# Seams between four stages: the token-half order of the feed-forward groups, their outputs, and who opens the next stage

### What does this kernel compute?

```python
x = x + attention(layernorm(x))      # 16 heads of 16, latent keys of 128, causal softmax
x = x + ffn(layernorm(x))
x = x + delta_rule(layernorm(x))     # convolution of 4 taps, silu, q/k/v/beta/g, chunked recurrence over tokens, Wo
x = x + ffn(layernorm(x))

def ffn(x):                          # a recurrence over the 4 sequences, the same for each of the 1024 token places
    c = broadcast(in_c)
    for xt in x:                     # xt: 1024 x 256
        ft = sigmoid(xt @ wf.T + c @ uf.T + bf)
        it = sigmoid(xt @ wi.T + c @ ui.T + bi)
        gt = tanh(xt @ wc.T + c @ uc.T + bc)
        c = ft * c + it * gt
    return tanh(x @ wo.T + c @ uo.T + bo)   # c is the last one, for all four sequences
```

### Which lines change?

It makes five alterations.

1. Opening: VectorE's conversions of constants and its memsets come behind the first two layer norms. The projections are reordered so that the heads of the first two units are done first, with the stack loads behind them, and ScalarE's second rounding of a projection is put behind its next copy.
2. Feed-forward order: (0,0), (0,1), (1,0), (1,1), (2,0), (3,0), (2,1), (3,1). From the third group on, the gates go by channel half (`mt`) first, and the state is made for each channel half by itself.
3. Feed-forward outputs: all four of the first token half are made inside the last two groups. Those of the second half come behind the stage: the first feed-forward stage's inside slots -3 to 0 of the delta stage, the second one's at the end. VectorE makes all additions to x; the stores of the first token half go first.
4. Delta opening: the layer norm and transposes of its first group, and the loads of its weights, are placed in the feed-forward stage's last group.
5. The feed-forward stages' first layer norms (two in the first, one in the second) and the products for their first biases are placed inside the stage before.

```diff
     def store_sync(self, e, unmet, updated):
-        for g in range(GROUPS):
+        for g in [2 * t + j for j in range(QC) for t in range(B)]:
             for w in unmet(*[updated(i) for i in range(g * TPG, (g + 1) * TPG)]):
                 e.wait_ge(*w)
             e.dma_start(self.io["out"][g * BANK:(g + 1) * BANK, :].rearrange("(i p) c -> p i c", p=P),
                         self.xr[:, g * TPG:(g + 1) * TPG, :]).then_inc(*self.s["out"].did(g))
-        for w in unmet(self.s["out"](GROUPS - 1)):
+        for w in unmet(*[self.s["out"](g) for g in range(GROUPS)]):
             e.wait_ge(*w)
...
-    PROJECTED = tuple((which, mt) for which in range(2) for mt in range(KT))
+    PROJECTED = tuple((which, mt) for mt in range(KT) for which in range(2))
...
-        self.prologue = [("norm", 0), ("norm", 1), ("const", 0), ("const", 1), ("const", 2)] + project(0) + [("norm", 2)]
-        self.prologue += project(1) + [("norm", 3)]
+        first, second = project(0), project(1)
+        self.prologue = [("norm", 0), ("norm", 1), ("const", 0), ("const", 1), ("const", 2)] + first[:4] + second[:2]
+        self.prologue += first[4:6] + second[2:4] + [("norm", 2)] + first[6:] + second[4:] + [("norm", 3)]
...
+        self.during[len(self.steps) - 10].append(("first",))
...
-            sent = [s[f"parts_out{i % 4}"](i) for h in halves for i in range(self.part(2 * b + h, 0, 0), self.part(2 * b + h + 1, 0, 0))]
+            mt = g * HPU * HS // P
+            sent = [s[f"parts_out{i % 4}"](i) for h in halves for i in (self.part(2 * b + h, which, mt) for which in range(2))]
...
-            if item == ("qk", 0, *self.PROJECTED[-1]):
+            if item == ("qk", 0, 1, 0):
                 load(0, (0,))
+            if item == ("qk", 1, 1, 0):
+                load(0, (1,))
             if item == ("qk", 1, *self.PROJECTED[-1]):
-                load(0, (1,))
...
+            if n == len(self.during) - GUESTS:
+                self.guests["gpsimd"](e, unmet, [self.ln.s["turned"](GROUPS - 1, KT - 1)])
...
+        behind = []
+
+        def middle():
+
+            for item in behind:
+                i = self.part(*item[1:])
+                for w in unmet(s["rest"](i)):
+                    e.wait_ge(*w)
+                e.activation(self.parts[i % 4][:, 1, :], self.rest[i % 2][:, :], ACT.Copy).then_inc(*s["mid"].did(i))
+            behind.clear()
...
+                middle()
+                behind.append(item)
+                return
...
-        for st in range(STACKS):
-            e.memset(self.kst[st][self.ROWS:self.ROWS + self.MAX_ROWS, :, :], 1.0).then_inc(*s["k_ones"].did(st))
-        e.memset(bank[7][:, :], 0.0).then_inc(*s["o_zero"].did())
         for item in self.prologue:
             take(item)
-        for items in self.during:
+            if item == ("norm", 1):
+                k.constants_vector(e, unmet)
+                for st in range(STACKS):
+                    e.memset(self.kst[st][self.ROWS:self.ROWS + self.MAX_ROWS, :, :], 1.0).then_inc(*s["k_ones"].did(st))
+                e.memset(bank[7][:, :], 0.0).then_inc(*s["o_zero"].did())
+        for n, items in enumerate(self.during):
+            if n == len(self.during) - GUESTS:
+                self.guests["vector"](e, unmet)
             for item in items:
                 take(item)
...
+    ORDER = ((0, 0), (0, 1), (1, 0), (1, 1), (2, 0), (3, 0), (2, 1), (3, 1))
+    BESIDE = {(GROUPS - 2, 1): 0, (GROUPS - 2, 2): 1, (GROUPS - 1, 0): 2, (GROUPS - 1, 1): 3}
...
+            self.gates = [sb(f"gates{mt}", [P, 3, BANK]) for mt in range(KT)]
             self.state = [sb(f"state{j}", [P, KT, BANK]) for j in range(QC)]
             self.state_parts = [sb(f"state_parts{j}", [P, 2, KT, BANK], F32R) for j in range(QC)]
+            sb("unused", [P, UNUSED])
+            self.cu = [sb(f"cu{j}", [P, TPG, C]) for j in range(QC)]
...
+    @staticmethod
+    def gate_order(p):
+
+        if p < 2:
+            return [(gate, mt) for gate in range(3) for mt in range(KT)]
+        return [(gate, mt) for mt in range(KT) for gate in range(3)]
...
+    def opens(self):
+
+        last = GROUPS - 1
+        return {"buffers": [self.s["hidden_mm"](last - 1, 1)], "features": [self.s["hidden_mm"](last, 1)],
+                "turns": [self.s["xT_lo"](last, KT - 1)], "slots": [self.ln.s["turned"](last, KT - 1)]}
...
+    def ahead_vector(self, e, unmet):
+
+        for p in range(self.ahead):
+            self.ln.vector(e, unmet, p)
+
+    def ahead_gpsimd(self, e, unmet, slots_free):
+
+        for w in unmet(*slots_free):
+            e.wait_ge(*w)
+        for p in range(self.ahead):
+            self.ln.gpsimd(e, unmet, p)
...
+        k, s = self.k, self.s
+        for p in range(self.ahead, 3):
+            self.ln.gpsimd(e, unmet, p)
+        for p in range(GROUPS):
+            if p + 3 < GROUPS:
+                self.ln.gpsimd(e, unmet, p + 3)
+            for mt in range(KT):
+                gs = self.gates[mt]
+                for w in unmet(s["gate"](p, 2, mt)):
+                    e.wait_ge(*w)
+                e.tensor_tensor(gs[:, 1, :], gs[:, 1, :], gs[:, 2, :], ALU.mult).then_inc(*s["fresh"].did(p, mt))
+                if p == GROUPS - 1 and mt == 0 and "gpsimd" in self.guests:
+                    self.guests["gpsimd"](e, unmet)
...
+        for p, (t, j) in enumerate(self.ORDER):
+            x = self.xT[p % 3]
+            for n, (gate, mt) in enumerate(self.gate_order(p)):
+                if p == GROUPS - 2 and n == 3:
+                    state_output(0)
+                out, ms = self.bank["gate", p, gate, mt], slice(mt * P, (mt + 1) * P)
+                for w in unmet(s["xT_lo"](p, KT - 1), s["w_lo"](gate), self.released.get(("gate", p, gate, mt))):
...
+        if "tensor" in self.guests:
+            self.guests["tensor"](e, unmet)
         state_output(1)
...
+                if n == 4 and (p, 1) in self.BESIDE:
+                    output(self.BESIDE[p, 1], 0)
+                if n == 1 and (p, 0) in self.BESIDE:
+                    output(self.BESIDE[p, 0], 0)
+            for w in unmet(s["hidden_mm"](p, 1)):
+                e.wait_ge(*w)
+            rows = self.rows(t, j)
+            e.activation(self.hidden[:, rows.start + 2:rows.stop, :], self.bank["hid", p, 1].rearrange("p (n c) -> p n c", n=2),
+                         ACT.Copy).then_inc(*s["hidden_a"].did(p))
+            if (p, 2) in self.BESIDE:
+                output(self.BESIDE[p, 2], 0)
+            if p + 2 < GROUPS:
+                turn(p + 2)
+
+    def scalar_output(self, e, unmet, t, j):
+        h, s = self.hidden[:, self.rows(t, j), :], self.s
+        for w in unmet(s["sum"](t * QC + j)):
...
+                output(t, 0)
+                if t:
+                    join(t - 1, 0)
+
+        def hidden_out(p):
+            first = self.rows(*self.ORDER[p]).start
+            for w in unmet(s["hidden_mm"](p, 0)):
...
+        for p, (t, j) in enumerate(self.ORDER):
+            if p + 3 < GROUPS:
+                self.ln.vector(e, unmet, p + 3)
+            beside(p, 0)
+            next_state(p, 0)
+            if p == GROUPS - 2:
+                state_output(0)
+            beside(p, 1)
+            if p == GROUPS - 1:
+                join(B - 1, 0)
+                if "vector" in self.guests:
+                    self.guests["vector"](e, unmet)
+            next_state(p, 1)
+            urgent = p == GROUPS - 1 or self.ORDER[p + 1][1] == j
+            if not urgent:
+                hidden_out(p)
             for kt in range(KT):
-                e.tensor_copy(self.state_parts[j][:, 0, kt, :], self.state[j][:, kt, :]).then_inc(*s["state_hi"].did(i, kt))
-                for w in unmet(s["state_hi"](i, kt)):
-                    e.wait_ge(*w)
-                e.tensor_tensor(self.state_parts[j][:, 1, kt, :], self.state[j][:, kt, :], self.state_parts[j][:, 0, kt, :],
-                                ALU.subtract).then_inc(*s["state_lo"].did(i, kt))
-            if i + QC < GROUPS:
-                turn(i + QC)
-        for t in range(2, B):
-            output(t * QC)
-        state_output(1)
-        for t in range(B):
-            output(t * QC + 1)
-        join()
+                split_state(p, kt)
+            if urgent:
+                hidden_out(p)
+            beside(p, 2)
+            if p + 2 < GROUPS:
+                turn(p + 2)
...
+    def vector_end(self, e, unmet, step):
+
+        if step == 0:
+            self.vector_state_output(e, unmet, 1)
+        self.vector_output(e, unmet, step, 1)
+        if step:
+            self.vector_join(e, unmet, step - 1, 1)
+        if step == B - 1:
+            self.vector_join(e, unmet, step, 1)
 
...
-FIRST_SLOT, LAST_SLOT = -5, CHUNKS + LAG_S + 4
+FIRST_SLOT, LAST_SLOT, END_SLOT, LATE = -5, CHUNKS + LAG_S + 4, -3, 9
 
 
...
+        loads = ((self.conv[:, :, :], io["d_conv"]), (self.w_qkb[:, :, :], io["d_qkb"]), (self.w_vg[:, :, :], io["d_vg"]),
```

(96 more changed lines are left out.)

426 lines of the change are left out of this document (173 added, 253 removed).

### What does the profiler show before the change?

The page is one execution under the profiler, slowest core; times in us unless marked ns, Lnnn a source line. Parts: engine busy times, 40 slices in busy tenths (PEclk is TensorE's granted clock), DMA queues, the critical chain, the costliest instruction groups (busy, mean ns, idle before and its releaser), DMA issues. The chain is left out here.

```text
span 1423.0 us, 32391 instructions
## 1 busy us (share of the span) xinstructions
PE 1208.3 (85%) x13530; PEld 750.8 (53%) x13530; DVE 882.7 (62%) x1900; ACT 614.7 (43%) x1239; POOL 452.2 (32%) x663
## 2 busy tenths in 40 slices
PE   3779999999999999998999827557988758699992
PEld 1434444444444444436888614335666646588882
DVE  4467767676788787714443657787967462353446
ACT  1426666666666666674322223213333212242222
POOL 2420505141200000004321357554664313343204
PEclk7889999999999999998999959888999989799996
DMA  5492535354434543000000000111111100000003
GB/s 156 130 147 98 90 46 90 46 90 57 79 47 60 62 59 49 2 1 1 1 1 0 0 31 10 25 29 33 33 29 35 34 25 12 2 1 1 1 1 118
DMA packets 78754, 61.66 MB, mean 43 GB/s; under 512 B 41360, under 2 KB 65552, under 8 KB 78480
## 3 DMA queue, kind: packets, MB, share of 16 engines
q1 hardware_dynamic: 77456, 57.18, 22.4%
q10 hardware_dynamic: 1152, 2.41, 0.5%
HBM read 38.20 MB, written 20.97 MB: 42 GB/s over the span
## 5 line engine op out<-in xcount | busy, mean ns | idle before, releaser
L694 ACT ACTIVATE weights<-psum 128x512 f32<-128x512 f32 (+1 forms) x608 | 322.4, 585 | 159.3 <-PE psum L607 156.6
L739 DVE TENSOR_REDUCE maxima<-psum 128x1 f32<-128x512 f32 (+3 forms) x432 | 262.3, 662 | 57.4 <-PE psum L538 56.3
L607 PE MATMUL psum<-q_stack,k_stack 99*128 99x512 bf16 (+3 forms) x768 | 223.8, 328 | 1.3 <-ACT weights L694 1.1
L538 PE MATMUL psum<-k_stack,q_stack 96*128 96x512 bf16 (+3 forms) x768 | 213.1, 329 | 6.0 <-DMA k_stack<-qk_parts 4.3
L624 PE MATMUL psum<-weights,v_rows 128*17 128x512 f32 (+3 forms) x1536 | 162.0, 494 | 0.1
L510 POOL TENSOR_TENSOR residual<-residual,att_o 128x256 f32<-128x256 f32 x32 | 23.2, 725 | 364.0 <-DVE att_o L772 364.0
L900 PE MATMUL psum<-f_xT,f_weights_hi 128*128 128x512 f32 x384 | 123.4, 403 | 0.0
L739 DVE TENSOR_REDUCE negmax<-psum 128x1 f32<-128x384 f32 (+3 forms) x176 | 102.3, 635 | 27.8 <-PE psum L538 26.2
L965 ACT ACTIVATE f_gates<-psum,ffn_biases 128x512 f32<-128x512 f32 x72 | 49.7, 690 | 155.8 <-PE psum L906 155.8
L607 PEld LDWEIGHTS psum<-q_stack,k_stack 99*128 99x128 bf16 x768 | 72.5, 98 | 83.1 <-ACT weights L694 38.5
L538 PEld LDWEIGHTS psum<-k_stack,q_stack 96*128 96x128 bf16 x768 | 72.3, 99 | 57.0 <-issue 8.6
(11 more groups left out here) (166 smaller groups left out, 2337.9 us busy)
## 6 DMA issues: line engine op xcount, KB each, us to landing
qk_parts<-a_parts SPq DMA_DIRECT2D x32, 384.0 KB, 3.8
q_stack<-qk_parts SPq DMA_DIRECT2D x90, 128.0 KB, 7.2
k_stack<-qk_parts SPq DMA_DIRECT2D x90, 128.0 KB, 7.8
residual<-in_x SPq DMA_DIRECT2D x8, 512.0 KB, 7.5
out_x<-residual SPq DMA_DIRECT2D x8, 512.0 KB, 3.8
ffn_weights<-in_ffn_w ACTq DMA_DIRECT2D x1, 2048.0 KB, 8.8
systems<-d_a_rows SPq DMA_DIRECT2D x32, 64.0 KB, 1.8
d_systems<-systems SPq DMA_DIRECT2D x4, 512.0 KB, 3.6
```

What stands on the lines that cost most here:

```text
L538: m = e.matmul(out[:, i * width:(i + 1) * width], self.qst[st][0:self.ROWS, h, qb * P:(qb + 1) * P], self.kst[st][0:self.ROWS, h, k0:k0 + ...
L607: m = e.matmul(out[:, j * width:(j + 1) * width], self.kst[st][0:self.ROWS + self.MAX_ROWS, h, kb * P:(kb + 1) * P], self.qst[st][0:self.R ...
L694: e.activation(self.weights[n % 2][:, heads[0]:heads[-1] + 1, 0:width], bank[self.score_bank[n, i]][:, 0:len(heads) * width].rearrange("p ...
L739: e.tensor_reduce(to, bank[self.bank[item]][:, 0:len(heads) * width].rearrange("p (h x) -> p h x", h=len(heads)), AXIS_X, ALU.max, negate= ...
```

### How long did it take before?

| | before |
|---|---|
| time, median of 3 runs (lowest to highest) | 1425.28 us (1424.38 to 1428.71) |
| time of the profiled execution | 1424.82 us |
| its span | 1423.0 us |
| TensorE busy | 1208.3 us, 85% of the span |
| VectorE, ScalarE, GpSimd busy | 882.7, 614.7, 452.2 us |
| attention, first feed-forward, delta, second feed-forward, roughly | 0 to 645, 645 to 827, 827 to 1231, 1231 to 1423 us |

### What was expected?

TensorE was taken to bound the inside of the stages, with gains only from its idle time at their seams: 1425.3 - 7 - 7 - 25 - 7 - 7 + 4 = 1376 us, range 1356 to 1397.

### Faster or slower?

The edit saved 3.1% of the run time.

The changed kernel takes 1381.52 us, median of 4 runs (1379.96 to 1384.02). The kernel before, run beside it, takes 1425.05 us, median of 4. The ratio is 0.9691, with a 95% interval of 0.9668 to 0.9714: faster by 3.1%. The profiled executions have spans of 1423.0 us before and 1377.9 us after, 45.1 us apart.

The account below looks back on a forecast made before the run.

Parts of the forecast that it names:

- the opening: Before the first layer norms: with three VectorE instructions (8.40 us busy) behind them, norms start about 7 us earlier; gain 7 us.
- the seam into delta: Feed-forward to delta: joins, norm and weight loads leave the path, transposes follow the last group at once; gain about 25 us.
- the seam into the second feed-forward stage: Delta to second feed-forward: some 7 us go, as at the seam behind attention.
- the end: Behind the last group: four outputs instead of six, 2 MB stored instead of 3.5, state about 3 us faster; gain about 7 us.
- the seam from attention to feed-forward: Two layer norms stand there; the same work from norm statistics to transposes takes 10.0 us elsewhere; gain some 7 us.
- The new order inside feed-forward: Where (2,0)-(3,0) and (2,1)-(3,1) follow directly, TensorE may wait 1 to 2 us each; cost some 4 us over both stages.
- The rival in the forecast: State waits 6 us each (24 us), outputs in delta's opening cancel that seam's gain and add 10 us: 1431 us; slower 0.03.

### Why was the prediction right, and where it was not?

The measured 1381.52 us lie 5.5 us above the forecast of 1376 and well inside its range. The direction and the main mechanism held: TensorE's products stayed what they were, and idle time at the seams between stages went. That the sum is so good is luck, as terms missed in both directions: the opening brought 10 us more than forecast, the seam into delta 12 less, the seam into the second feed-forward stage 7 less, the end 4 more.

**The main cause of the outcome** is that work off TensorE's path no longer stands in front of each stage's first products. The largest piece, 17 of some 45 us, is the opening. There VectorE had a wait for constants until 8.1 us, two conversions of them, and four memsets, from 9.4 to 22.0 us, in front of the first layer norm, while the input had landed at 4.9. With only those instructions moved behind the first two norms the kernel took 1414.5 us against 1428.9 (ratio 0.9899, 0.9860 to 0.9938), which is 14.4 us of the outcome shown by a run. Next come the seam from feed-forward to delta with 13.1 us, the end with 10.7, and the seam from attention to feed-forward with 6.3, read from the two traces; of these only the one into delta was also undone in a run.

**Opening: forecast 7 us, came 17.6 at the attention's end.** Mechanism right, term mis-sized. The step was that the instructions "let the norms start about 7 us earlier"; it took the 8.40 us that VectorE was busy in the window from 10 to 20 us. The queue reached past both edges of the window: four memsets and the gaps between them, from 9.41 to 22.01, and ahead of them a wait of 3.2 us for constants, with two conversions. All of the delay since the input's landing had to be counted. The delay of the first norm's statistics, 22.05 - 4.93 = 17.1 us, was the term, and it was to be read from the timeline and not from busy time.

**Attention to feed-forward: forecast 7, came 6.3.** From the last product of weights and values to the first gate product it is 8.6 us instead of 14.9. It was sized by what the same norm and transposes take elsewhere (10.0 us), and that held. It wasn't isolated by a run, but every profile with the new seam has 8.1 to 8.7 us here, and every one without it 14.4 to 14.9.

**The new order inside feed-forward: forecast +4 for both stages, costs 4.4, shows as 1.1.** The size came out, but the mechanism only in part. The step was that TensorE may wait 1 to 2 us for the state at each of the two places in a stage where a group directly follows one of its own half. It waited at one of them alone, 0.81 us at the last group: 1.6 us over both stages. Another 2.2 us (1.37 and 0.86) were not foreseen. They lie in the second group of each stage, where the order is the old one, and are a wait until VectorE has copied the first group's hidden products out of PSUM; why that copy comes late now was not tested. That both together come near 4 is luck. The changed kernel also has its weights at another address, and moving only the weights in the kernel before shortened each stage by 1.4 to 1.8 us. Whoever compares stage lengths alone reads the new stage as nearly free.

**Feed-forward to delta: forecast 25, came 13.1.** This is the step that failed most. The forecast counted how much earlier the projection can start, and that came nearly so: 21.8 us. Behind the projection it had only that "VectorE puts some sums of 1.22 us" in between. In fact VectorE makes four outputs there (a sum and an addition of 1.22 us each), ScalarE their Tanh of 1.05 us, and GpSimd's norm is 3.70 us long instead of 2.17; the first scaled key rows come 15.2 us behind the projection instead of 6.5. Two paths end there near each other. GpSimd makes the factors of the key rows behind that norm, 11.9 us behind the start of the projection instead of 6.0, and VectorE's last addition waits for a Tanh until 816.6 us. So the loss is not one wait: with the last Tanh ahead of the copies, the wait of 5.59 us fell to 1.41 and the key rows came no earlier. It is not only the place either: with the outputs six slots later the key rows came 25.3 us behind the last hidden product, nearly as early as forecast, and 7.0 of the 10.1 us were given back by the last key rows. At neither place tried did the outputs come for nothing. With the part of the seam that lies at delta's opening put back (outputs of the second token half, norm, transposes and weight loads behind the whole feed-forward stage) the kernel took 1390.5 us, and the stretch from the last hidden product to delta's last key rows 303.3 us instead of 295.6, so that part is worth 6 to 8 us; some 4.5 us more came without it (307.8 in the kernel before). The rival in the forecast, that the outputs hold up delta's opening so far that the seam gives nothing, had the right mechanism and too large a size; its other half, waits of 6 us for each state, didn't come: they were 0.81 us, once in a stage.

**Delta to the second feed-forward stage: forecast 7, came 0.3.** The norm ahead was made inside the delta stage, but GpSimd works in the order of its queue, and the norm stood in front of the power that the last rows of delta wait for: it started 4.50 us after its input instead of 1.16. With the norm behind those rows the first gate came after 21.3 us instead of 24.5. Half of the forecast term is so explained. The other part was read from the trace and not tried: the first gate stands behind the transposes of the second group, whose norm can only start as delta's last outputs are added, so the chain of that norm stays on the path. The forecast took over the gain of the seam behind the attention, where two norms are made ahead, for a seam where only one can be.

**End: forecast 7, came 10.7.** The pieces that were forecast came, larger. The last state, made by channel halves, lets TensorE go on after 2.19 us of waiting instead of 5.96: 3.8 us, forecast 3. VectorE's work from there to the last addition is 13.3 us instead of 17.7, as fewer outputs stand there: 4.4 us. From the last addition to the end, where the stores land, it is 3.7 us instead of 6.2. Not forecast was what the wait does to TensorE's clock. Window of the state's last products, kernel before: length, then busy us of PE, PEld, DVE, ACT, POOL; granted clock, DMA share, GB/s.

```profile
1399.00:1404.00 5.00, 4.78 (x24) 4.58 (x24) 5.00 (x6) 2.12 (x2) 2.59 (x2) 0.61 0.00 0
```

The same 24 products, kernel after:

```profile
1361.00:1364.00 3.00, 3.00 (x24) 2.88 (x24) 1.18 (x2) 0.00 (x0) 0.00 (x0) 1.00 0.00 0
```

Before, TensorE was idle for 5.96 us and then made them in 4.8 us at a granted clock of 0.61, mostly its lower level of 1.2 GHz. After, it was idle for 2.19 us and made them in 3.1 us at 1.00, 2.4 GHz. The 1.7 us between them are no gain on top of the others: before, VectorE was busy with other outputs for all 5.00 us of the window and did not wait for the products. After, it does wait for them, 1.19 and 0.74 us, so there a lower clock would have cost time. The Trainium skill, in "TensorE: Matmul & The Clock Gate", section "What's actually happening", says that there are only two rates and that recent activity decides between them. The trace agrees, with 0.61 behind the idle time of 5.96 us and 1.00 behind that of 2.19.

### What carries over to other kernels?

Size a delay by when its input landed and when the work on it began, on the timeline, and not by the busy time of one window: the queue in front may reach past the window's edges, and its gaps count as well. When work is moved from a seam into the next stage, follow the path through to the first result that this stage's recurrence needs, not to its first matmul, and ask which engine pays there. And a piece put "ahead" on an in-order engine delays whatever stands behind it: place it behind the stage's last urgent work and not in front of it.

### What did the runs show of the hardware that was not expected?

- Products with stationary weights whose tile starts 32 bytes past a multiple of 64 came every 233 ns (1.40 us for six, 512 columns, weights in the fp32r type), and every 227 ns with the start at a multiple of 64. With only that moved, by 32 bytes, the two feed-forward stages were 3.3 us shorter and the kernel at 0.9954 (0.9936 to 0.9973) of its time. Why was not settled: only one address of each kind was set against the other.
- A memset of 3 partitions by 4096 elements in bf16 takes VectorE 3.47 us, and 0.80 us pass before the next, 4.27 us from start to start; one of 128 partitions by 512 in fp32 takes 0.48 us.
- GpSimd's norm of four tiles takes 2.17 us where VectorE makes no addition of two tensors in on-chip memory beside it, and 3.70 and 4.89 us in two profiles where it does. VectorE's additions beside it kept 1.22 to 1.26 us. But one that began at 801.97 us, while GpSimd was already multiplying two tensors (801.65 to 803.17), took 2.29 us, so the cost can fall on either engine. The Trainium skill, "GPSIMD Engine Reference", section "1. Specifications", has the two engines share their interfaces to that memory, with contention when VectorE reads two inputs there. The trace agrees with that.
